# Mamba and expert layer on eight cores: first units' B and decays by products, projection folded into later sums

### Which function is being tuned?

```python
h = tok(x)                                   # depthwise conv, stride 2, norm over the clip, PReLU
h = h + attn(_layernorm(h, axis=-1))         # (mamba forward + mamba backward) * 0.5
h = h + ffn(_layernorm(h, axis=-1))          # top-2 of 8 experts
# mamba, one direction
x, z = split(u @ in_w.T)
x = silu(causal_conv4(x) + conv_b)
dt, Bm, Cm = split(x @ xproj_w.T)            # 16, 16, 16
delta = softplus(dt @ dt_w.T + dt_b); A = -exp(A_log)
h = exp(dt_t[:, :, None] * A) * h + (dt_t * u_t)[:, :, None] * B_t[:, None, :]   # for each token
y = einsum('bdn,bn->bd', h, C_t) + x * D
return (y * silu(z)) @ out_w.T               # 128 -> 64
# ffn: softmax of logits, top 2, out = sum over experts of weight_e * (gelu(xf @ w1 + b1) @ w2 + b2)
```

### What was edited?

- Unit 0's B is made by four products with a replicated weight (`b_rep`, kept in the buffer of `hidden` until the experts need it), which VectorE copies into `bcrep`. The C of unit 0 still goes through DRAM.
- The decays of units 0 and 1 are made from `spread` products (eight instead of four), with a signal after half of each; unit 1's delta is neither written to nor read from DRAM.
- The gated result goes into `sz`. The `out` job and its copy into `h` are gone: `ecen` adds the centring of `h` and two products with a centred projection (`wo_centered`, made once by `woc`), and the base sum of the experts gets `h` and both projections, six more products.
- `delta` has four slots instead of two; `rstd` is gone, `sq` takes its place.
- Warm-up products are narrower (4 x 32 columns of output, 128 or 384 moving columns), go to the bank that the next product will use, and are also put between the steps. Five late ones are gone.
- The order lists are new for each engine; `du` is placed in them by name. Only x 0 and x 1 go ahead of `dt` 0. Loads are reordered, `twin` goes by SyncE's queue.

```diff
 BEFORE = {
-    'pe': [('warm', 0), ('warm', 1), ('warm', 2), ('wdt',), ('warm', 3), ('warm', 4), ('warm', 5), ('warm', 6), ('warm', 7),
-        ('warm', 8), ('mean', 0), ('warm', 9), ('gvar', 0), ('warm', 10), ('warm', 11), ('warm', 12), ('warm', 13),
-        ('warm', 14), ('cen', 0), ('cen', 1), ('warm', 15), ('warm', 16), ('var', 0), ('var', 1), ('x', 0), ('x', 1),
-        ('x', 2), ('x', 3), ('dt', 0), ('bc', 0), ('dt', 1), ('bc', 1), ('du', 0), ('du', 1), ('mean', 1), ('gvar', 1),
-        ('spread', 0), ('spread', 1), ('spread', 2), ('dt', 2), ('spread', 3), ('dt', 3)],
...
+    'pe': [('warm', 11), ('mean', 0), ('gvar', 0), ('wdt',), ('warm', 10), ('warm', 13), ('warm', 20), ('cen', 0), ('var', 0),
+        ('warm', 12), ('mean', 1), ('warm', 18), ('x', 0), ('x', 1), ('b', 0), ('dt', 0), ('b', 1), ('b', 2), ('b', 3),
+        ('warm', 17), ('bc', 0), ('warm', 19), ('warm', 14), ('warm', 15), ('spread', 0), ('du', 0), ('du', 1),
+        ('spread', 1), ('dt', 1), ('bc', 1), ('cen', 1)],
+    'act': [('conv', 0), ('conv', 1), ('gvar', 0), ('cen', 0), ('wdt',), ('var', 0), ('x', 0), ('x', 1), ('dt', 0),
+        ('softplus', 0), ('spread', 0)],
+    'pool': [],
+    'dve': [('conv', 0), ('mean', 0), ('prelu', 0), ('conv', 1), ('mean', 1), ('un', 0), ('b', 0), ('positive', 0), ('b', 1),
+        ('b', 2), ('delta', 0), ('du', 0), ('b', 3)],
...
+        30: [('du', 31), ('exp', 1, 2), ('hid', 2, 0), ('exp', 1, 3), ('hid', 2, 1), ('hid', 2, 2), ('base', 1),
+            ('hid', 2, 3), ('exp', 2, 0), ('hid', 2, 4), ('hid', 2, 5), ('hid', 2, 6), ('exp', 2, 1), ('sum', 7),
+            ('ecen', 3), ('hid', 2, 7), ('exp', 2, 2), ('cwt', 2), ('evar', 3), ('warm', 1007), ('late base', 2),
+            ('hid', 3, 0), ('exp', 2, 3), ('hid', 3, 1), ('logit', 3), ('hid', 3, 2), ('hid', 3, 3), ('last exp', 0),
+            ('hid', 3, 4), ('hid', 3, 5), ('hid', 3, 6), ('last exp', 1), ('hid', 3, 7), ('cwt', 3), ('last exp', 2),
+            ('last exp', 3), ('late base', 3)],
...
-GATING_AT = {0: (68, 85), 1: (93, 111), 2: (121, 150)}
+GATING_AT = {0: (59, 78), 1: (97, 111), 2: (120, 171)}
...
+                elif kind == "b":
+                    wait_xs(pe, 0)
+                    wait_loaded(pe, "b_rep")
+                    products = [(to[:, 0:T], w["b_rep"][:, n], xs[:, 0])]
                 elif kind == "spread":
-                    pe.wait_ge(dl_ready, 1)
+                    unit, g = divmod(n, DG)
+                    pe.wait_ge(dl_ready, unit + 1)
                     wait_loaded(pe, "sel_d")
-                    products = [(to[:, 0:T], w["sel_d"][:, n], delta[:, 0])]
...
-                elif kind == "out":
-                    rows = slice(CH * (n % 2), CH * (n % 2) + CH)
-                    mm(to[rows, 0:T], w["ident"][rows, rows], h[rows, n // 2], start=True, stop=False)
-                    pe.wait_ge(wo_halved, 1)
+                elif kind == "woc":
+                    for r in range(2):
+                        m = mm(to[:, P * r:P * r + P], w["wot"][:, r], w["twin"][0:CH, 0], start=True, stop=True)
+                    m.then_inc(job_ready, 1)
+                elif kind == "ecen":
+                    mm(to[:, 0:T], w["twin"][:, n % 2], h[:, n // 2], start=True, stop=False)
                     for r in range(2):
                         wait_taken(pe, ("sum", 2 * n + r))
-                        m = mm(to[rows, 0:T], w["wo"][:, r], yz[:, r], start=False, stop=(r == 1))
+                        m = mm(to[:, 0:T], wo_centered[:, r], sz[:, 2 * n + r], start=False, stop=(r == 1))
                     m.then_inc(job_ready, 1)
...
+            def keep_warm(entry):
+
+                kind, n = WARMED[entry]
+                if kind == "du":
+                    wait(pe, drive_ready, 2 * (n - 1))
+                    to = ps_du[:, n % 2]
+                else:
+                    wait(pe, job_taken[n % BANKS], n // BANKS)
+                    to = ps_job[:, n % BANKS]
+                if entry[0] == "warm" and entry[1] < EARLY_WARMS:
+                    wait_loaded(pe, "average")
+                    moving = w["average"][:]
+                else:
+                    wait_loaded(pe, "sel_d")
+                    moving = w["sel_d"][:, 0:3].rearrange("p a b -> p (a b)")
+                for t in range(0, P, WARM_COLUMNS):
+                    columns = slice(t, t + WARM_COLUMNS)
+                    mm(to[columns, 0:moving.shape[1]], w["average"][:, columns], moving, start=True, stop=True)
...
                 for ch in range(CHUNKS):
-                    m = mm(to[0:CT, CH * ch:CH * ch + CH], h[rows, n // 2, ch:T:CHUNKS], w["ident"][rows, rows],
-                           start=False, stop=(ch == CHUNKS - 1))
+                    columns = to[0:CT, CH * ch:CH * ch + CH]
+                    mm(columns, h[rows, n // 2, ch:T:CHUNKS], w["ident"][rows, rows], start=False, stop=False)
+                    for r in range(2):
+                        m = mm(columns, sz[:, 2 * n + r, ch:T:CHUNKS], w["wo"][:, r], start=False, stop=(ch == CHUNKS - 1 and r == 1))
...
+                    r, g = divmod(n, DG)
+                    wait(act, state_ready, 2 * (n - DEC_SLOTS + 1))
                     for k in range(NG):
-                        ins = act.activation(dec[:, n, k * T + 1:k * T + T], bank(entry)[:, 1:T], ACT.Exp,
-                                             scale=decay[:, 1, n * NG + k:n * NG + k + 1])
+                        at = n * NG + k
+                        ins = act.activation(dec[:, n % DEC_SLOTS, k * T + 1:k * T + T], bank(entry)[:, seg(r)], ACT.Exp,
+                                             scale=decay[:, 1, at:at + 1])
+                        if k == NG // 2 - 1:
+                            ins.then_inc(spread_half, 1)
...
-                elif kind == "add":
-                    job = ("out", n)
-                    rows = slice(CH * (n % 2), CH * (n % 2) + CH)
-                    wait_job(act, job)
-                    act.activation(h[rows, n // 2], bank(job)[rows, 0:T], ACT.Copy).then_inc(taken(job), 1)
...
+                elif kind == "b":
+                    wait_job(v, entry)
+                    v.tensor_copy(bcrep[:, 0, 0, n], bank(entry)[:, 0:T]).then_inc(taken(entry), 1)
...
-                if g == 0:
-                    if n == 0:
-                        v.wait_ge(b_in0, 16 * NN)
-                    else:
-                        v.wait_ge(bc_in[n % 2], 16 * NN * (n // 2 + 1))
+                if g == 0 and n:
+                    v.wait_ge(bc_in[n % 2], 16 * NN * (n // 2 + 1))
...
-                v.tensor_tensor(yz[:, r], bank(("sum", n))[:, 0:T], sz[:, n], ALU.mult).then_inc(taken(("sum", n)), 1)
+                v.tensor_tensor(sz[:, n], bank(("sum", n))[:, 0:T], sz[:, n], ALU.mult).then_inc(taken(("sum", n)), 1)
```

More of the change, by code:

```diff
@@ L99 @@
     'pe': {
[L100 to L126, removed]
+        1: [('du', 2), ('var', 1), ('spread', 2), ('spread', 3), ('spread', 4), ('x', 2), ('z', 0), ('x', 3)],
@@ new lines @@
+        2: [('du', 3), ('z', 1), ('gvar', 1), ('bc', 2), ('dt', 2)],
+        3: [('du', 4), ('dt', 3), ('spread', 5), ('bc', 3), ('spread', 6), ('woc',), ('spread', 7)],
+        4: [('du', 5), ('cen', 2), ('cen', 3), ('var', 2), ('z', 2), ('var', 3)],
+        5: [('du', 6), ('sum', 0), ('warm', 1015), ('z', 3), ('x', 4), ('x', 5), ('z', 4)],
+        6: [('du', 7)],
+        7: [('du', 8), ('x', 6), ('z', 5), ('warm', 1002), ('z', 6), ('z', 7), ('x', 7), ('bc', 4)],
+        8: [('du', 9), ('sum', 1), ('dt', 4), ('dt', 5)],
@@ new lines @@
+        9: [('du', 10), ('ecen', 0)],
+        10: [('du', 11)],
+        11: [('du', 12), ('bc', 5), ('dt', 6)],
+        12: [('du', 13), ('dt', 7), ('warm', 1013)],
+        13: [('du', 14), ('evar', 0), ('sum', 2), ('logit', 0), ('bc', 6)],
+        14: [('du', 15), ('warm', 1000), ('warm', 1010)],
+        15: [('du', 16)],
+        16: [('du', 17), ('warm', 1004), ('warm', 1008), ('bc', 7), ('sum', 3)],
+        17: [('du', 18), ('warm', 1005), ('warm', 1012)],
+        18: [('du', 19), ('hid', 0, 0), ('hid', 0, 1), ('hid', 0, 2), ('hid', 0, 3), ('hid', 0, 4), ('hid', 0, 5),
+            ('hid', 0, 6), ('ecen', 1)],
@@ new lines @@
+        19: [('du', 20)],
+        20: [('du', 21), ('hid', 0, 7), ('exp', 0, 0), ('evar', 1), ('warm', 1018), ('warm', 1016)],
+        21: [('du', 22), ('exp', 0, 1), ('sum', 4), ('warm', 1014)],
+        22: [('du', 23)],
+        23: [('du', 24), ('hid', 1, 0), ('exp', 0, 2), ('hid', 1, 1), ('logit', 1), ('exp', 0, 3), ('cwt', 0)],
+        24: [('du', 25), ('sum', 5), ('warm', 1006)],
+        25: [('du', 26), ('base', 0), ('hid', 1, 2), ('hid', 1, 3)],
+        26: [('du', 27), ('hid', 1, 4), ('hid', 1, 5), ('hid', 1, 6), ('ecen', 2), ('hid', 1, 7)],
@@ new lines @@
+        27: [('du', 28), ('exp', 1, 0)],
+        28: [('du', 29), ('evar', 2), ('sum', 6)],
+        29: [('du', 30), ('exp', 1, 1), ('logit', 2), ('warm', 1024), ('cwt', 1)],
```

(125 more changed lines are left out.)

117 lines of the change are left out of this document (47 added, 70 removed), and 4 rows, old and new, of the table BESIDE.

### Where does the old version spend its time?

The page is one execution under the profiler, slowest core; times in us unless marked ns, Lnnn a source line. Parts: engine busy times, 40 slices in busy tenths (PEclk is TensorE's granted clock), DMA queues, the critical chain, the costliest instruction groups (busy, mean ns, idle before and its releaser), DMA issues.

```text
span 272.1 us, 2932 instructions; the slowest of 8 cores (265.4 to 272.1 us)
## 1 busy us (share of the span) xinstructions
PE 209.6 (77%) x864; PEld 123.2 (45%) x864; DVE 206.6 (76%) x286; ACT 160.6 (59%) x287; POOL 145.2 (53%) x66
## 2 busy tenths in 40 slices
PE   0898576461978985696667995997885999999994
PEld 0764142120425422233213635844443957577783
DVE  0536578987999799999999599999999379304232
ACT  2227739639881889779956595672966045152720
POOL 0500000289998759995959977597654096004000
PEclk9999968868697999586597996599999558996895
DMA  6600294880679470189367469038000000000000
GB/s 126 173 0 0 49 220 97 161 228 27 157 140 198 96 132 14 56 179 205 73 126 172 112 123 207 11 81 158 0 4 1 0 0 17 0 0 2 0 14 14
DMA packets 17215, 22.97 MB, mean 84 GB/s; under 512 B 2276, under 2 KB 16208, under 8 KB 17200
## 3 DMA queue, kind: packets, MB, share of 16 engines
q1 hardware_dynamic: 16912, 22.63, 39.1%
q10 hardware_dynamic: 288, 0.16, 0.3%
HBM read 20.48 MB, written 2.30 MB: 84 GB/s over the span
## 4 chain that ended last, share of the span: by engine, by line
PE 38%; DVE 19%; DMA 15%; issue 14%; ACT 7%; POOL 4%; SPq 2%; DVEq 0%; ACTq 0%; POOLq 0%
PE ps_job L524 29%; DVE states L1094 8%; PE ps_b L524 5%; DVE ps_b L1080 5%; DMA delta_scratch<-delta 5%; DMA bcrep<-bc_scratch 4%; PE ps_du L524 4%; ACT dec L869 3%; DMA w_average<-in_average 2%; DMA bc_scratch<-bc 2%; DMA drep<-delta_scratch 2%; ACT L736 1%; POOL states L1173 1%; SPq L490 1%; SPq L478 1%
## 5 line engine op out<-in xcount | busy, mean ns | idle before, releaser
L1173 POOL TENSOR_TENSOR states<-states,bcrep 128x1500 f32<-128x1500 f32 (+1 forms) x32 | 105.7, 3319 | 19.6 <-DVE states L1094 19.6
L1094 DVE TENSOR_TENSOR_SCAN states<-dec,ps_b 128x750 f32<-128x750 f32 x64 | 107.1, 1700 | 3.4 <-ACT dec L814 1.9
L869 ACT ACTIVATE dec<-drep,decay 128x374 f32<-128x374 f32 x112 | 57.7, 593 | 11.5 <-DVE states L1094 6.3
L1080 DVE TENSOR_TENSOR ps_b<-ps_du,bcrep 128x750 f32<-128x750 f32 x64 | 58.0, 934 | 4.7 <-PE ps_du L524 4.4
L524 PE MATMUL ps_du<-du,w_sel_d 128*128 128x375 f32 x64 | 32.8, 615 | 18.2 <-DVE ps_b L1080 13.0
L742 ACT ACTIVATE hidden<-ps_job,w_cols 128x375 f32<-128x375 f32 x32 | 18.2, 574 | 35.1 <-PE ps_job L524 34.7
L524 PE MATMUL ps_job<-eun,w_w 128*128 128x375 f32 x64 | 31.6, 629 | 4.6 <-ACT bc L742 2.0
L524 PE MATMUL ps_job<-w_w,hidden 128*125 128x64 f32 x144 | 27.7, 360 | 7.1 <-DVE x_or_prod L976 4.0
L524 PEld LDWEIGHTS ps_job<-w_w,hidden 128*125 128x125 f32 x144 | 27.9, 282 | 9.4 <-issue 5.8
L736 ACT ACT_TABLE_LOAD x22 | 28.2, 1283 | 3.4 <-DVE states L1094 1.5
L1147 POOL TENSOR_TENSOR series<-exp_part,series 128x750 f32<-128x750 f32 x3 | 5.4, 1806 | 43.1 <-ACT series L798 43.1
(11 more groups left out here) (127 smaller groups left out, 268.1 us busy)
## 6 DMA issues: line engine op xcount, KB each, us to landing
bcrep<-bc_scratch SPq DMA_DIRECT2D x28, 375.0 KB, 7.2
drep<-delta_scratch SPq DMA_DIRECT2D x28, 187.5 KB, 4.5
bcrep<-bc_scratch SPq DMA_DIRECT2D x8, 187.5 KB, 4.9
delta_scratch<-delta SPq DMA_DIRECT2D x3, 375.0 KB, 2.6
x_or_prod<-in_x SPq DMA_DIRECT2D x2, 375.0 KB, 6.2
w_w<-in_w SPq DMA_DIRECT2D x1, 512.0 KB, 5.2
delta_scratch<-delta SPq DMA_DIRECT2D x2, 187.5 KB, 8.5
out<-result SPq DMA_DIRECT2D x4, 93.8 KB
```

The source lines that it names most:

```text
L869: ins = act.activation(dec[:, step % DEC_SLOTS, k * T + 1:k * T + T], drep[:, n % 2, g, seg(r)], ACT.Exp, scale=decay[:, 1, at:at + 1])
L1080: v.tensor_tensor(ps_b[:, part].rearrange("p (a b) -> p a b", b=T), ps_du[:, step % 2, 0:T].unsqueeze(1).to_broadcast([P, NG // 2, T]), bc ...
L1094: v.tensor_tensor_scan(states[:, step % ST_SLOTS].rearrange(flat)[:, part][:, order], dec[:, step % DEC_SLOTS, r + i * half:r + i * half + ...
L1173: g.tensor_tensor(states[:, step % ST_SLOTS, part], states[:, step % ST_SLOTS, part], bcrep[:, n % 2, 1, part], ALU.mult)\
```

### What were the times without the change?

| | us |
|---|---|
| time, median of 3 runs (lowest to highest) | 274.71 (274.53 to 275.15) |
| profiled execution: time | 273.95 |
| profiled execution: span of the slowest core | 272.1 |
| cores' spans | 265.4 to 272.1 |
| busy: TensorE, VectorE, ScalarE, GpSimd | 209.6, 206.6, 160.6, 145.2 |
| first scan starts, last scan ends | 41.38, 231.14 |

### What did the forecast say?

A chain of short steps bounds the start, VectorE mid-kernel, a TensorE-led chain the tail. 274.7 - 9.4 + 3 - 2.5 + 1.5 = 267.3 us, with less VectorE idling 266.8 us, between 261.5 and 271.5 us.

### Faster or slower?

Change in run time: +1.3%.

| | before | after |
|---|---|---|
| time, median (lowest to highest) | 274.93 us (274.53 to 278.43) | 278.09 us (277.87 to 281.16) |
| ratio to before, 95% interval | | 1.0129 [1.0083, 1.0176] |
| span of the slowest core in the profile | 272.1 | 276.1 |
| first scan starts | 41.38 | 35.99 |
| last scan ends | 231.14 | 220.95 |

The kernel became 1.3% slower. In some executions of each kernel here the cores of a die show a lower granted clock and the time is some per cent longer; the ratios leave these executions out, the medians and extremes given with them do not. At the start the change gained what it was made for: the scans begin 5.4 us earlier and end 10.2 us earlier. What follows the last scan grew by 14.2 us.

What follows compares the result with a forecast made beforehand.

Steps and rivals of the forecast that it cites:

- The start and the scans: From kernel start through the scans: first scan near 32 us, 9.4 us earlier, then 3 us lost and 2.5 us regained.
- work moved behind it: Behind the first scan: delta, un and half of the B copies fall on a full VectorE, some 3 us more.
- 2.5 us back for the decays: After the first scan: unit 1's decays no longer wait for DRAM, a gain of about 2.5 us.
- the 1.94 us of the first scan's row: At the start: first scan said to begin at 41.38 us, 1.94 us after ScalarE was asked for decays.
- The tail: Behind the last scan, a 41 us chain led by TensorE: copy gain, longer base sums and clip 2's experts, together 1.5 us worse.
- twice 2 to 3 us for the new products: Tail: six more products lengthen each base sum by about 2 to 3 us, twice behind the last scan.
- 2.4 us for the copy of h: Tail: the copy of h and the wait before it, 0.48 + 1.91 us, leave the chain.
- more of clip 2's experts would fall there: Tail: more of clip 2's experts falls behind the last scan; no size of its own, within the 1.5 us worse.
- The view that misled: Mid-kernel: from the first scan on VectorE sets the pace, busy for 39.78 of 40 us.
- The strongest way to the other side: Scans and tail: late deltas delay scans while TensorE is held, giving 9 us back, 276 us; chance of slower 0.09.
- late deltas of the second pair: On ScalarE: these deltas follow eight steps of decays made from products and the scans wait; part of the 9 us lost.
- late gating: Clip 2: its late gating, with the added warm-up products, holds TensorE; part of the 9 us lost.

### Why was the prediction wrong?

The prediction was 266.8 us, in a range of 261.5 to 271.5 us, faster at 0.87. Measured were 278.1 us, 1.3% slower. The main cause is the six products that the folded output projection puts into each base sum of the experts. Only the two sums behind the last scan count. They lie in a tail where TensorE has no idle time, and with clip 2's six in place TensorE runs some 14 us at the low clock right behind them, without them not. With the six left out of the sums of clips 2 and 3 the kernel took 267.8 us, 10.3 us less, and with them left out of all four sums 267.6 us.

**The start and the scans: right in sum.** The prediction put the first scan at 32 us, then took 3 us for work moved behind it and gave 2.5 us back for the decays, so that the scans should end about 9 us earlier. The first scan came at 35.99 us, 5.4 us earlier instead of 9.4. The missing 4 us are mostly in the first products by x, which the prediction took at their old durations:

```profile
21.59 5.03 PE L550 MATMUL ps_job<-un,w_conv_rep 128*128 128x375 f32 x8 [0.45 <-DVE un L988]
```

Eight records (four products) in 5.03 us, where before, in the same place, it was sixteen in 5.31:

```profile
22.62 5.31 PE L524 MATMUL ps_job<-un,w_conv_rep 128*128 128x375 f32 x16 [1.14 <-DVE un L932]
```

So half of the products took nearly as long, and dt 0 reached ScalarE at 27.91 us, only 0.7 us earlier than before. But the last scan ended at 220.95 us instead of 231.14, 10.2 us earlier, since VectorE idled less between its scans. The sum of these terms was off by about 1 us, as one miss made up for another: that is luck. The prediction also read the 1.94 us of the first scan's row as the time since ScalarE was asked for decays; the row says that VectorE stood idle that long until they came. Its sum does not use it.

**The tail: the step that failed.** The prediction let the tail grow by 1.5 us. Its own terms didn't give that: twice 2 to 3 us for the new products, less 2.4 us for the copy of h, is 1.6 to 3.6 us before anything of clip 2's experts is added. The tail grew by 14.2 us, in three parts:

- *The sums' products, 6.0 us.* Clip 2's sum takes 4.35 us instead of 1.80 without the six products, clip 3's 5.9 instead of 2.5. The estimate of 2 to 3 us each was near: 2.6 and 3.4 us, the latter at the low clock. What was wrong was the credit against it, 2.4 us for the copy of h and ScalarE's wait ahead of it. That wait was for TensorE's products, most of which stay. With the fold alone put on the kernel before, the way from clip 3's skip product to clip 2's base sum fell from 12.1 to 10.8 us: 1.0 us is product work that TensorE no longer does, and only 0.3 us was the wait, because TensorE had other products to run while ScalarE copied. A wait that stands in the chain of waits is no gain when TensorE is full around it.
- *The low clock behind clip 2's sum, 4.6 us against the kernel without these six products, about 2 us against the kernel before.* The prediction held TensorE's durations in the tail fixed. In the changed kernel clip 3's first experts run at a granted clock of 0.50, the 1.2 GHz level: here its second expert product, in a row of TensorE's timeline.

```profile
247.65 1.57 PE L550 MATMUL ps_job<-eun,w_w 128*128 128x375 f32 x2
```

  With the six products left out of clip 2's sum alone the same product stands as follows.

```profile
245.26 0.85 PE L550 MATMUL ps_job<-eun,w_w 128*128 128x375 f32 x2
```

  That kernel took 271.5 us, 6.6 us less than the changed one, of which the products themselves are 2.6. But the kernel before, whose sum had no such products, ran into the low clock there as well, for a shorter time. Here are the first four of clip 3's first expert products, and all engines' window over them:

```profile
248.94 5.35 PE L524 MATMUL ps_job<-eun,w_w 128*128 128x375 f32 x8
...
250.00:255.00 5.00, 5.00 (x13) 2.97 (x12) 1.64 (x9) 2.32 (x5) 0.40 (x1) 0.56 0.00 0
```

  Clip 3's eight first expert products take 8.3 us before, 10.1 in the changed kernel and 6.2 without clip 2's six. So of what the low clock costs here, 1.8 us are growth. The Trainium skill, "TensorE: Matmul & The Clock Gate", section "What's actually happening", says that the gate follows "how busy the PE has been recently" and that it knows only two levels. The windows here, between 0.50 and 1.00, agree with two levels; but the engine was busy for 5.00 of 5.00 us ahead of the fall as during it, so the busy time of a profile doesn't tell when it falls.
- *Clip 2's experts left behind, 4.1 and 2.6 us.* From the last scan's end to clip 2's base sum it is 18.9 us against 14.8. TensorE, busy for 38.5 of 40 us from 160 us on, is at the fourth of clip 2's eight first expert products when the scans end; before, seven were through. And where before all of clip 2's experts were done ahead of its base sum, the new order puts the last group of their second products behind it, into the stretch that grew by 6.6 us (the second row here, 2.62 us). The prediction named this, that more of clip 2's experts would fall there, and left it without a size. The low clock is in it too: from 221 to 228 us it was 0.53, where the kernel before had 1.00 from its last scan to clip 2's sum.

```profile
220.67 1.53 PE L550 MATMUL ps_job<-eun,w_w 128*128 128x375 f32 x2
...
245.24 2.62 PE L550 MATMUL ps_job<-w_w,hidden 128*125 128x64 f32 x12
```

  The first row is the fourth of these products. The last four of clip 2's first expert products (from 220.67 to 228.07 us, with six second ones between them) take 5.2 us; four such products take 3.0 us at the full clock in the run without clip 2's six. So about 2 of the 4.1 us are low clock; the rest is what TensorE couldn't follow of the 10.2 us. This part was read from the traces; no run isolates it.

The sum: 6.0 + 1.8 + 4.1 + 2.6 = 14.5 us of growth, against the 14.2 us measured; a warm-up product of 0.44 us that is gone from clip 3's part is about the difference. 14.2 less the 10.2 us of the earlier scans is the 4.0 us by which the profiled span grew, and the medians differ by 3.2 us.

**The view that misled.** The prediction took VectorE as what sets the pace in mid-kernel, from 39.78 busy us of 40. TensorE was busy for 33.27 of 40 in the same row, and for 26.77 of 31 us from 200 us on. TensorE had 17% and 14% to spare. A change that moves work onto TensorE and shortens VectorE's path by 10 us had to use that up.

**The strongest way to the other side** was named as late deltas of the second pair, with warm-up products and late gating holding TensorE. The first two did not happen: no scan of the changed kernel's trace waited for ScalarE's decays, and without the warm-up products between the steps it took 283.1 us, 4 to 5 us more. With them the clock was higher, by more than their time cost. The late gating of clip 2 was not tested.

What stays open is how the changed kernel would do with the projection in its old place and lists made for that. With the old job put back and the lists otherwise kept, the kernel took 284.4 us. TensorE stood still for ScalarE's copy of h for 14.0 us, so that run doesn't answer it. Open is also what makes the clock fall. Clip 2's six products were not enough for it everywhere: with the fold put on the kernel before, the clock from clip 2's sum to clip 3's was 0.82 on the slowest core, against 0.80 without it (on the other seven 0.84, against 0.82 to 0.91).

### What carries over to other kernels?

Before a fold that trades an evacuation for products is taken as a gain, look at the stretch behind the last step of the pacing engine: where TensorE is busy from end to end there, each product costs its full time, and a wait for a copy that other products hide costs almost nothing (here 0.3 us). When one of two nearly full engines is sped up, count what the other has to spare in the same windows; that is the ceiling. And price products in a dense tail at the clock that they leave behind them, which only a run shows: here leaving six of them out gave 2.6 us for themselves and 4.6 us in what followed. Look for the same low clock in the kernel before, as a part of the 4.6 us stood there already.

### What did the hardware show that was not expected?

- The granted clock fell while the profile shows no idle time of TensorE. In the changed kernel it had been busy for 20.00 of 20 us, then ran at 0.50 from about 244 to 258 us. What came just before was clip 2's base sum: 4.35 us of products with at most 192, mostly 64 moving columns, each with its own weight load. With 1.80 us of them in the same place, the clock stayed at 1.00 up to 255 us. Yet in the kernel before, behind 1.71 us of them, it was 0.56 from 250 to 255 us on the slowest core. So a long sum isn't needed for the fall, and whether its length, the kind of product or the work ahead of it matters isn't told apart by these runs.
- The first products by x (four of them, 5.03 us) took about twice the time that each takes later, while the records of the granted clock show 1.00 in that stretch. It is 0.63 us from one record to the next, as for products of this size at a granted clock of 0.50 in the tail. What made them slow isn't shown.
- Warm-up products placed between the steps, on an engine that is busy for 83% of the span, were worth 4 to 5 us (283.1 us without, 278.1 with; as ratios to the kernel before 1.028 and 1.013), with a clock of 0.91 against 0.74 from 200 to 220 us.
